# Message layer of a graph and expert kernel: node-major f32 products in place of split products and a turn

### What is the reference?

```python
x = layernorm(x)                                  # (16, 512, 128)
s = x @ w_se.T + b_se                             # 3 columns
A = exp(-(sq[:, :, None] + sq[:, None, :] - 2 s s^T)) * mask
msg = relu(x @ w_msg.T + b_msg)                   # (16, 512, 128)
x_nmp = einsum('bnm,bmd->bnd', A, msg)
# x_conv: 1x1 conv, relu, 17-tap conv, residual, relu; both feed a GRU with x
...
x = x + graph_layer(layernorm(x)); x = x + experts(layernorm(x))
```

### What was edited?

The messages' product is made with the nodes on the partitions: for each of four groups of 128 nodes, `xlT` (f32, not split) is the stationary operand and the f32 weights are the moving one, and the result is in the layout that `msg_t` needs. The bias is the first term of each sum: a float32r matmul of a block of ones with a table `bm_r` that holds the high half of the bias in one row and its low half in another. One ScalarE activation (Relu) evicts M in place of an activation and a copy. The three matmuls of the split product in `head` and the four transposes are gone. The weights `wm` and the bias rows `bm_raw` get loads of their own; `bm_r` is made by two VectorE instructions at the start of `small_tables`, in graph 0. TensorE's wait for `z_tanh` moves from `head` to the first distance matmul.

```diff
...
@@ -201,6 +202,9 @@
         late_end = sb("late_end", [P, 1024])
 
         b2_raw = sb("b2_raw", [P, P])
+        wm = sb("wm", [P, P])
+        bm_raw = sb("bm_raw", [2 * B2_LO, P])
+        bm_r = sb("bm_r", [2 * B2_LO, TT, P], F32R)
         b2_r = sb("b2_r", [P, TT, P], F32R)
 
         w_hi = sb("w_hi", [P, SPLIT_BLOCKS * P], F32R)
...
@@ -304,7 +308,7 @@
         t_run = sb("t_run", [1, LAST], I32)
 
         parts = {
-            "first": (SE, 3, w_raw[:, (TAPS + TAPS_B) * P:(TAPS + TAPS_B + 3) * P]),
+            "first": (SE, 2, w_raw[:, (TAPS + TAPS_B) * P:(TAPS + TAPS_B + 2) * P]),
             "conv_s": (CONV_S, TAPS_B, w_raw[:, TAPS * P:(TAPS + TAPS_B) * P]),
             "conv_a": (CONV_A, TAPS_A, w_raw[:, 0:TAPS_A * P]),
             "conv_b": (CONV_B, TAPS_B, w_raw[:, TAPS_A * P:TAPS * P]),
...
@@ -443,6 +447,8 @@
             for name in ("first", "conv_a", "conv_b"):
                 load(name)
             sp.dma_start(cst[:, P:], consts[:, P:]).then_inc(cst_loaded, 16)
+            sp.dma_start(bm_raw[:], weights[0:2 * B2_LO, BM_ROWS * P:(BM_ROWS + 1) * P]).then_inc(bm_loaded, 16)
+            sp.dma_start(wm[:], weights[:, MSG * P:(MSG + 1) * P]).then_inc(wm_loaded, 16)
             sp.dma_start(adj[:], adj_v[0]).then_inc(adj_loaded, 16)
             load("gates")
             sp.wait_ge(xl_ready, 1)
...
@@ -663,9 +669,20 @@
                 if not is_graph(g, 0):
                     pe.wait_ge(r_tanh, g)
                 product(G2[:], SE, xlT_h[:], xlT_l[:]).then_inc(pe_s, 1)
-                if not is_graph(g, 0):
-                    pe.wait_ge(z_tanh, g)
-                product(G1[:], MSG, xlT_h[:], xlT_l[:]).then_inc(pe_msg, 1)
+
+            def messages(g):
+
+                if is_graph(g, 0):
+                    pe.wait_ge(bm_step, 2)
+                    pe.wait_ge(wm_loaded, 16)
+                pe.wait_ge(xlT_f32, g + 1)
+                for t in range(NT):
+                    if t % TT == 0:
+                        pe.matmul(M[:, t * P:(t + TT) * P], ones_r[0:2 * B2_LO, :],
+                                  bm_r[:, :, :].rearrange("p t d -> p (t d)"), start=True, stop=False)
+                    last = pe.matmul(M[:, t * P:(t + 1) * P], xlT[:, t * P:(t + 1) * P], wm[:], start=False,
+                                     stop=(t % TT == TT - 1))
+                last.then_inc(pe_msg, 1)
 
             def iteration(g, tail, more, moe):
                 d = g - 1
...
@@ -710,9 +727,7 @@
                 conv_sum(5, TAPS_A)
                 tile_b(0)
                 bias_products(4)
-                pe.wait_ge(msg_f32, g + 1)
-                pe.wait_ge(xlT_f32, g + 1)
-                transposes(M, msg_f).then_inc(pe_msgT, 1)
+                messages(g)
                 if is_graph(g, 0):
                     pe.wait_ge(w_lo_done["conv_b"], 1)
                 pe.wait_ge(both_f32, g + 1)
...
@@ -721,6 +736,8 @@
                 if is_graph(g, 0):
                     pe.wait_ge(rows_set, 1)
                 pe.wait_ge(uv_split, g + 1)
+                if tail:
+                    pe.wait_ge(z_tanh, d + 1)
                 dist(0)
                 if tail:
                     pe.wait_ge(x1_ready, d + 1)
...
@@ -921,8 +938,6 @@
                 nc.scalar.copy(cv_h[:, 0:2, :], diff[:]).then_inc(diff_hi, 1)
                 tile_gelu(0)
                 tile_turned(1)
-                act.wait_ge(pe_msg, g + 1)
-                nc.scalar.activation(msg_f, G1[:], ACT.Relu, bias=vec[:, V_BM:V_BM + 1]).then_inc(msg_f32, 1)
                 act.wait_ge(xlT_split, g + 1)
                 if tail:
                     act.wait_ge(gru_step, 2 * d + 1)
...
@@ -936,8 +951,8 @@
                     act.wait_ge(x1T_ready, d + 1)
                 nc.scalar.activation(both, C2[:, 0:HALF], ACT.Identity, scale=dv[:, D_SC2:D_SC2 + 1],
                                      bias=dv[:, D_BI2:D_BI2 + 1]).then_inc(both_f32, 1)
-                act.wait_ge(pe_msgT, g + 1)
-                nc.scalar.copy(flat(msg_t), M[:]).then_inc(msg_done, 1)
+                act.wait_ge(pe_msg, g + 1)
+                nc.scalar.activation(flat(msg_t), M[:], ACT.Relu).then_inc(msg_done, 1)
                 for j in range(NT):
                     act.wait_ge(pe_dist, NT * g + j + 1)
                     nc.scalar.activation(ex[:, j, :], DIST[j][:], ACT.Exp, scale=2.0).then_inc(exp_done, 1)
...
@@ -1123,6 +1138,12 @@
                 return ap.unsqueeze(axis).broadcast_to(shape)
 
             def small_tables():
+                dve.wait_ge(bm_loaded, 16)
+                nc.vector.tensor_copy(bm_r[:], bm_raw[:].unsqueeze(1).broadcast_to([2 * B2_LO, TT, P])).then_inc(bm_step, 1)
+                dve.wait_ge(bm_step, 1)
+                low = slice(B2_LO, 2 * B2_LO)
+                nc.vector.tensor_tensor(bm_r[low, :, :], bm_raw[low, :].unsqueeze(1).broadcast_to([B2_LO, TT, P]),
+                                        bm_r[low, :, :].bitcast(F32), ALU.subtract).then_inc(bm_step, 1)
                 nc.vector.tensor_copy(tri_r[:], cst[:, C_TRI:C_TRI + P])
                 nc.vector.tensor_copy(tid[:], cst[:, C_TID:C_TID + NT])
                 nc.vector.tensor_copy(t_d[:], cst[0:1, C_BASE:C_BASE + EXPERTS])
...
@@ -1658,6 +1679,7 @@
             put(W1 + 2 * n + h, e["W1"][n][:, half])
             put(W2 + 2 * n + h, e["W2"][n][half, :])
     for row in (0, B2_LO):
+        w[row, BM_ROWS * P:(BM_ROWS + 1) * P] = g["b_msg"]
         w[row:row + EXPERTS, B2_ROWS * P:(B2_ROWS + 1) * P] = e["b2"]
 
     v = np.zeros((P, VCOLS), np.float32)
...
```

More of the change, by code:

```diff
@@ L76 @@
 B2_ROWS = W2 + 16
-BLOCKS = B2_ROWS + 1
+BM_ROWS = B2_ROWS + 1
+BLOCKS = BM_ROWS + 1
 WCOLS = BLOCKS * P
@@ L80 @@
 PADDED = NODES + 2 * PAD
-(V_G1, V_G2, V_V1, V_V2, V_B1, V_B2, V_M1, V_M2, V_IH, V_HH, V_GAMMA, V_BETA, V_SE, V_EB1, V_BR, V_BM,
- V_WR) = (0, 1, 2, 3, 4, 5, 6, 7, 8, 11, 14, 15, 16, 17, 33, 33 + EXPERTS, 34 + EXPERTS)
+(V_G1, V_G2, V_V1, V_V2, V_B1, V_B2, V_M1, V_M2, V_IH, V_HH, V_GAMMA, V_BETA, V_SE, V_EB1, V_BR,
+ V_WR) = (0, 1, 2, 3, 4, 5, 6, 7, 8, 11, 14, 15, 16, 17, 33, 33 + EXPERTS)
 VCOLS = V_WR + EXPERTS
@@ L181, in once @@
                 return early.enter_context(nc.sbuf_tensor(name, shape, dt))
-            w_raw = once("w_raw", [P, (3 + TAPS + TAPS_B) * P])
+            w_raw = once("w_raw", [P, (2 + TAPS + TAPS_B) * P])
             gates_raw = once("gates_raw", [P, 9 * P])
@@ L241, in gnn_moe @@
         ex = sb("ex", [P, NT, NODES])
-        s_f, msg_f = (ex[:, j, :] for j in range(1, 3))
+        s_f = ex[:, 1, :]
         xc_h = sb("xc_h", [P, NODES], F32R)
@@ L333, in gnn_moe @@
         rows_out = [sem(f"rows_out{i}") for i in range(2)]
-        pe_xnT, pe_xT, pe_conv1, pe_s, pe_msg, pe_dist, pe_rank, pe_conv2, pe_msgT = map(
-            sem, ("pe_xnT", "pe_xT", "pe_conv1", "pe_s", "pe_msg", "pe_dist", "pe_rank",
-                  "pe_conv2", "pe_msgT"))
+        pe_xnT, pe_xT, pe_conv1, pe_s, pe_msg, pe_dist, pe_rank, pe_conv2 = map(
+            sem, ("pe_xnT", "pe_xT", "pe_conv1", "pe_s", "pe_msg", "pe_dist", "pe_rank", "pe_conv2"))
         pe_conv_s = sem("pe_conv_s")
         pe_nmp, pe_r, pe_z, pe_hn, pe_n, pe_outT = map(sem, ("pe_nmp", "pe_r", "pe_z", "pe_hn", "pe_n", "pe_outT"))
-        xnT_f32, xlT_f32, h1_f32, s_f32, msg_f32, msg_done, gap_tanh, uv_hi, exp_done = map(
-            sem, ("xnT_f32", "xlT_f32", "h1_f32", "s_f32", "msg_f32", "msg_done", "gap_tanh", "uv_hi", "exp_done"))
+        xnT_f32, xlT_f32, h1_f32, s_f32, msg_done, gap_tanh, uv_hi, exp_done = map(
+            sem, ("xnT_f32", "xlT_f32", "h1_f32", "s_f32", "msg_done", "gap_tanh", "uv_hi", "exp_done"))
         both_f32, xc_hi, nmp_hi, r_tanh, z_tanh, gh_f32, n_tanh = map(
@@ L362, in gnn_moe @@
         b2_loaded, b2_step = sem("b2_loaded"), sem("b2_step")
+        wm_loaded, bm_loaded, bm_step = sem("wm_loaded"), sem("bm_loaded"), sem("bm_step")
         def hi(block, width=P):
@@ L1677 @@
     v[:, V_BR:V_BR + EXPERTS] = e["br"]
-    v[:, V_BM] = g["b_msg"]
     v[:, V_WR:V_WR + EXPERTS] = e["Wr"]
```

### What does the profiler show before the change?

The page is one execution under the profiler, slowest core; times in us unless marked ns, Lnnn a source line. Parts: engine busy times, 40 slices in busy tenths (PEclk is TensorE's granted clock), DMA queues, the critical chain, the costliest instruction groups (busy, mean ns, idle before and its releaser), DMA issues. The chain is left out here.

```text
span 617.5 us, 12898 instructions
## 1 busy us (share of the span) xinstructions
PE 588.4 (95%) x3936; PEld 517.6 (84%) x3936; DVE 480.1 (78%) x2014; ACT 367.9 (60%) x733; POOL 339.8 (55%) x249
## 2 busy tenths in 40 slices
PE   8999997979999999999999999999999997999996
PEld 6877876767889898989898898989797977999995
DVE  7989877778798979797979797988888875654332
ACT  5654634444848575766666675757575844655542
POOL 2000504040366767777768676768686855555775
PEclk9999998989999999999999999999999999999999
DMA  8625271825357565665656565656567656676854
GB/s 297 209 69 198 105 230 56 281 87 174 119 161 185 167 175 162 185 174 144 188 139 188 152 166 144 173 148 160 170 131 217 178 132 133 153 167 149 215 94 87
DMA packets 85860, 99.72 MB, mean 161 GB/s; under 512 B 7520, under 2 KB 62560, under 8 KB 85472
## 3 DMA queue, kind: packets, MB, share of 16 engines
q1 hardware_dynamic: 64064, 82.37, 42.2%
q0 software_dynamic: 21728, 16.53, 16.9%
HBM read 74.95 MB, written 30.39 MB: 171 GB/s over the span
## 5 line engine op out<-in xcount | busy, mean ns | idle before, releaser
L1024 POOL DMA_INDIRECT out<-y_t,xt x88 | 158.9, 1806 | 86.3 <-DMA out<-y_t,xt 47.7
L1059 POOL DMA_INDIRECT routed<-row,at_u x112 | 118.7, 1059 | 149.0 <-DVE at_u L1268 116.3
L570 PE MATMUL C<-cv_h,w_hi 128*128 128x256 f32 (+1 forms) x432 | 130.2, 301 | 10.9 <-ACT tz L937 8.6
L571 PE MATMUL C<-cv_l,w_hi 128*128 128x256 f32 (+1 forms) x432 | 124.4, 288 | 0.0
L572 PE MATMUL C<-cv_h,w_lo 128*128 128x256 f32 (+1 forms) x432 | 124.4, 288 | 0.0
L570 PEld LDWEIGHTS C<-cv_h,w_hi 128*128 128x128 f32 x432 | 82.7, 191 | 14.0 <-ACT tz L937 10.5
L571 PEld LDWEIGHTS C<-cv_l,w_hi 128*128 128x128 f32 x432 | 82.6, 191 | 0.9
L572 PEld LDWEIGHTS C<-cv_h,w_lo 128*128 128x128 f32 x432 | 82.6, 191 | 0.7
L761 PE MATMUL G<-ex,msg_t 128*128 128x512 f32 x128 | 57.7, 593 | 0.0
L651 PE MATMUL Y<-w_t,ge 128*128 128x128 f32 x424 | 55.8, 274 | 0.0
L651 PEld LDWEIGHTS Y<-w_t,ge 128*128 128x128 f32 x424 | 51.7, 191 | 3.1 <-issue 2.6
(11 more groups left out here) (273 smaller groups left out, 1603.5 us busy)
## 6 DMA issues: line engine op xcount, KB each, us to landing
w_t<-w_all SPq DMA_DIRECT2D x63, 392.0 KB
adj<-adj_t SPq DMA_DIRECT2D x16, 1024.0 KB
xt<-routed SPq DMA_DIRECT2D x63, 144.0 KB
wd<-w_all SPq DMA_DIRECT2D x11, 392.0 KB
x_ln<-x SPq DMA_DIRECT2D x16, 256.0 KB
x_res<-x_t SPq DMA_DIRECT2D x16, 256.0 KB
out<-x SPq DMA_DIRECT2D x15, 256.0 KB
w_all<-w_s SPq DMA_DIRECT2D x1, 3136.0 KB
```

Source lines behind the costliest of these rows:

```text
L570: pe.matmul(psum, hi(w), rhs_h, start=start, stop=False)
L571: pe.matmul(psum, hi(w), rhs_l, start=False, stop=False)
L1024: nc.gpsimd.indirect_dma_start(out=out, out_offset=bass.IndirectOffsetOnAxis(ap=xt[j][:, t, R_ID:R_ID + 1].bitcast(U32), axis=0), in_=y_t[ ...
L1059: nc.gpsimd.indirect_dma_start(out=routed, out_offset=bass.IndirectOffsetOnAxis(ap=ats_u[d % 2][:, n:n + 1], axis=0), in_=rows[d % 2][:, n ...
```

### How long did it take before?

| what | before |
|---|---|
| median of 3 runs | 619.15 us |
| the profiled execution, its own time | 619.32 us |
| its span in the trace | 617.5 us |
| PE busy | 588.4 us (95%), 3936 matmuls |
| PE weight loads busy | 517.6 us (84%) |
| DVE busy | 480.1 us (78%) |
| ACT busy | 367.9 us (60%) |
| POOL busy | 339.8 us (55%) |
| mean granted clock of TensorE | 0.993 |

### What was expected?

The prediction took TensorE's issue slots as the bound. A gain of 4.8 us in later graphs, a 3.9 us delay in graph 0 and 0 to 1.5 us of slow clock nearly cancelled: 618.6 us, likely 615.3 to 621.3 us.

### What happened to the run time?

Change in run time: +1.6%.

The changed kernel takes 628.64 us (median of 10 runs, 624.74 to 631.03) against 619.17 us (616.09 to 620.73): 1.0161 times the time, interval 1.0131 to 1.019, slower. On a second chip it was 628.85 against 620.95 us, 1.0123 (1.009 to 1.0155). The forecast was 618.6 us, 615.3 to 621.3. Times are medians; the profiled executions of two kernels of the experiments, the one with the 128-row bias and the second run of the early table, were 6 and 3.5 us above them, so traces are read for spacings and for what one graph loses against the next, not for the end.

A forecast was written before the change was run, and what follows sets the result against it.

The forecast's parts named there:

- TensorE is the bound, so its issue slots decide; ScalarE's saved eviction is worth nothing from 190 us on: From 190 to 500 us TensorE is busy 308.95 of 310 us; ScalarE's saving, about 0.7 us a graph, brings nothing.
- Four f32 matmuls cost what the four transposes did: In each graph's messages, four new f32 matmuls, priced at about 0.10 us each, take the replaced transposes' time.
- the forecast gain of 0.37 us: Net per graph: 0.69 us saved by dropping three split matmuls, less 0.24 us for bias and 0.08 us for type return.
- Two bias matmuls cost 0.24 us: In each graph's message product, the two added bias matmuls take 0.24 us of TensorE.
- A return from f32 to float32r costs 0.08 us: One more type return per graph, where the float32r matmul takes 0.36 instead of 0.28 us.
- The table is there at about 22.3 us and the convolution starts at about 23.1 us, 3.9 us later: Graph 0: the bias table, made behind the gate weights' low halves, delays the convolution from 19.24 us; TensorE idles about 4.5 us.
- The half clock was forecast as 0 to 1.5 us on top: Graph 0: after the idle wait a reduced clock, 0.59 over 4 us behind an earlier stall, might add about 1.5 us.
- The delay is passed on: Graph 0's 3.9 us delay stays, since TensorE is busy almost throughout until the pad transfers are issued.
- The stalls of graphs 3 and 4, for a store, wait away the gains made ahead of them: TensorE waits there for a store behind long pad transfers, 3.88 us in one graph; three graphs' savings are lost.
- The sum, -4.8 + 3.9 + 0 to 1.5, close to nothing: Whole kernel: later graphs' gain, graph 0's delay and its slow clock nearly cancel; 0.48 chance of within 0.3%.
- the 4.8 us of gain from the later graphs: About 13 of the 16 graphs keep their saving of 0.37 us each, 4.8 us in all.
- The forecast's way to slower, a second slow stretch of the clock and no gain before graph 5, 621.5 us: Alternative: another slow-clock stretch and no savings before graph 5 give about 621.5 us; chance of slower by over 0.3%, 0.20.

### Why was the prediction wrong?

The main cause of the slower kernel is twofold, and each half was shown by its own edit. The bias matmuls with 64 rows stand between f32 matmuls with 128 rows and lengthen the spacing of the matmuls on both sides, 0.78 us a graph; padding the table to 128 rows with zeros took that away and was worth 5.5 to 6.7 us. The bias table comes late in graph 0, TensorE stands 4.47 us for it and then runs at half clock (until 26.4 us in one trace, 28.0 to 28.6 us in four others); making the table early was worth 5.1 to 6.3 us. With both mended the kernel took 617.2 us, 4.2 us under the kernel before (ratio 0.9933, 0.9906 to 0.996), while as changed it was 7.6 us over it on the same chip and 10 us on the first.

- **TensorE is the bound, so its issue slots decide; ScalarE's saved eviction is worth nothing from 190 us on: right.** TensorE stayed busy for 310.0 of 310 us there, and that ScalarE was busy for 8.9 us less in that stretch (199.4 against 208.3) brought no time.
- **Four f32 matmuls cost what the four transposes did: wrong, the first mis-sized term.** The prediction took the eight f32 instructions of an expert tile for eight matmuls. They are four: the trace of the changed kernel has eight instructions for four matmuls of the messages, 112 ns apart, 0.89 us in all, where each transpose is one instruction and they are 109 ns apart, 0.44 us. That is 0.45 us a graph, more than the forecast gain of 0.37 us. With the bias over 128 rows the new matmuls take 1.16 us a graph where the old ones took 1.17, and the trace shows that kernel level with the one before. The Trainium skill, "FP8 and Floating Point Precision", TensorE Precision Notes, says that true FP32 takes four passes through the array; the trace agrees: an estimate from that count, 4 x 128 columns at 2.4 GHz, is 213 ns, and the two instructions take 224 ns.
- **Two bias matmuls cost 0.24 us: wrong, the term that cost most per graph.** With 64 rows they cost 1.02 us a graph (the matmuls of the messages take 1.94 us with them and 0.92 us without). The 0.24 us was read from a bias matmul of 128 rows, and is what they cost with 128 (1.16 less 0.92 us). The starts around a 64-row one are 205, 313 and 213 ns apart, against 118, 121 and 108 ns around the 128-row one. With 64 rows the block took 1.73 us, with 128 rows 1.13 us, without bias 0.81 us. The Trainium skill, "TensorEngine Tiling (Array Packing)", Tiling Modes, Key Properties, says that changing the tiling mode drains TensorE; the trace agrees as far as it goes: the spacing is longer on both sides of the 64-row matmul, and it goes when the rows are made equal. That a drain is what happens inside is argued, not shown.
- **A return from f32 to float32r costs 0.08 us: wrong, but small.** It was read from durations, 0.36 against 0.28 us. The starts show no cost: behind f32 matmuls the next two starts of a 128-row float32r matmul are 31 and 201 ns on, 232 ns for two, as much as 2 x 118 ns elsewhere.
- **The table is there at about 22.3 us and the convolution starts at about 23.1 us, 3.9 us later: right in the wait, too small in its effect.** TensorE stood until 22.55 us. But the block ran at half clock, 25.27 - 22.55 = 2.7 us long and not 0.8, so the convolution began 6.0 us late, and the aggregation of graph 0 6.6 us late. The half clock was forecast as 0 to 1.5 us on top; it came, and it stretched a block that was longer at full clock too.
- **The delay is passed on: right.** The kernel before with nothing but that wait was 6.2 us behind in graph 0, 6.9 us in graph 15, and 4.7 us slower at the end (ratio 1.0075, 1.0049 to 1.01).
- **The stalls of graphs 3 and 4, for a store, wait away the gains made ahead of them: wrong.** In the kernel with the wait alone they simply came 6 us later and lasted 6.8 us, against 7.5 and 7.8 us in two traces of the kernel before. In the kernels with the new product ScalarE held TensorE up for 2.2 to 4.4 us there, with or without a delay in graph 0, and that gave 2.5 to 3.3 us back in graph 3 in all traces but one (the second with an early table and 64 rows, 0.2 us). This is most of the net gain of the kernel with both edits. The cause that the prediction named, a store, does not fit the trace either: ScalarE's copies of the turned states wait for TensorE's own count of them, which comes 5.0 us after the last turn starts in graph 3 of the kernel before and 0.5 us after in the changed kernel, where 0.3 us is usual in later graphs. What holds TensorE's counts up, and why the stall is shorter with the new product, stays open; no run here tests it. With the old product and the late wait that count came 1.3 us after its turn and the stall was still 3.3 us, as TensorE's next count came 3.5 us after its matmul.
- **The sum, -4.8 + 3.9 + 0 to 1.5, close to nothing:** in the two traces it is +6.6 us in graph 0, +0.3 to graph 2, -3.3 in graph 3, +6.0 from there to graph 15 (0.69 to 0.78 in seven of these twelve graphs), and -1.4 in the tail: 8.2 us of span. The term that failed is the 4.8 us of gain from the later graphs; it was a loss of 6.0 us.
- **The forecast's way to slower, a second slow stretch of the clock and no gain before graph 5, 621.5 us:** a slow stretch did come, in graph 0, and the wait with it cost 4.7 us by itself. The rest came from the matmuls of each graph, which no alternative of the forecast had as a loss.

### What carries over to other kernels?

Before pricing a matmul from a row, check that the row has the same number of rows in the array, the same type, and count how many instructions of the trace make one matmul of the program. A matmul over 64 rows put between matmuls over 128 costs more than one padded with zeros to 128 rows (0.78 us for two of them here). Whatever TensorE needs first in a new place has to be ready there: a table made behind other work cost a wait of 4.5 us, and the half clock came on top.

### What was not expected of the hardware?

- A 64-row float32r matmul of 256 columns among 128-row f32 matmuls made the next starts 313 and 213 ns instead of 121 and 108 ns, and the start before it 205 instead of about 112 ns.
- With 4.5 us without work in graph 0 the granted clock was 0.50 from 23.0 to 26.4 us in one trace of the changed kernel, and from 21.1 us, still within the idle time, to 28.0 us in its other trace; in the kernel before with that wait alone it was so from 21.2 to 28.0 us. Ahead of it, from 8 us on at the latest, the clock had been full.
- Making the table early gave nearly as much as all of the 64-row loss, though it acts once and the other in 16 graphs.
- In graph 3 of the kernel before TensorE's count of its turned states comes 5.0 us after the last turn starts (5.1 us in its trace on the second chip), against 0.3 us in later graphs; ScalarE stands for it, and TensorE for ScalarE.
